# Second layer's MLP in 13 blocks of 512 rows and 9 of 256, alternately

**Profile.** The page is one execution under the profiler, slowest core; times in us unless marked ns, Lnnn a source line. Parts: engine busy times, 40 slices in busy tenths (PEclk is TensorE's granted clock), DMA queues, the critical chain, the costliest instruction groups (busy, mean ns, idle before and its releaser), DMA issues. The chain is left out here.

```text
span 1690.3 us, 37660 instructions
## 1 busy us (share of the span) xinstructions
PE 1561.1 (92%) x15112; PEld 1419.2 (84%) x15112; DVE 1045.4 (62%) x2514; ACT 692.7 (41%) x1639; POOL 448.9 (27%) x459
## 2 busy tenths in 40 slices
PE   7999999967999996999999995499999999999993
PEld 4799999956888985999999985389898889898982
DVE  4478778764776766677777764255555555555551
ACT  4466656643343433566555641122222222222220
POOL 1121111110110102012333225223444434434442
PEclk9999999988999997999999985699999999999997
DMA  7256667744566642133333344657868788677745
GB/s 241 40 153 171 177 183 199 196 147 137 188 209 216 220 128 71 44 86 100 110 98 101 100 146 170 215 172 254 262 221 270 216 250 262 208 268 238 246 116 143
DMA packets 134288, 294.62 MB, mean 174 GB/s; under 512 B 20689, under 2 KB 94521, under 8 KB 129122
## 3 DMA queue, kind: packets, MB, share of 16 engines
q1 hardware_dynamic: 116450, 260.15, 48.6%
q0 software_dynamic: 17664, 32.06, 8.6%
HBM read 218.11 MB, written 78.77 MB: 176 GB/s over the span
## 5 line engine op out<-in xcount | busy, mean ns | idle before, releaser
L292 PE MATMUL scores<-hs,up 128*128 128x512 f32 (+1 forms) x1701 | 439.6, 398 | 4.0 <-DVE hs L1541 4.0
L292 PEld LDWEIGHTS scores<-hs,up 128*128 128x128 f32 (+1 forms) x1701 | 308.8, 189 | 60.8 <-DVE hs L1541 5.0
L1524 ACT ACTIVATE gel<-scores,bup 128x512 f32<-128x512 f32 x171 | 117.8, 689 | 420.5 <-PE scores L292 420.5
L1621 DVE CAST gelu_hi<-gel 128x512 fp32r<-128x512 f32 x243 | 108.2, 445 | 290.4 <-ACT gel L1524 289.7
L292 PE MATMUL gemm<-hs,wqk 128*128 128x256 f32 (+1 forms) x1792 | 246.4, 289 | 5.6 <-ACT qkT L804 3.3
L292 PEld LDWEIGHTS gemm<-hs,wqk 128*128 128x128 f32 (+1 forms) x1792 | 225.8, 193 | 9.6 <-ACT qkT L804 4.5
L1689 PE MATMUL probT_ps<-dn,gelu_hi 128*128 128x288 f32 x972 | 207.7, 302 | 1.0 <-DVE y L1564 1.0
L1689 PE MATMUL gemm<-dn,gelu_hi 128*128 128x288 f32 x972 | 201.0, 295 | 0.0
L1689 PEld LDWEIGHTS probT_ps<-dn,gelu_hi 128*128 128x128 f32 x972 | 163.9, 189 | 16.7 <-issue 1.4
L1473 POOL DMA_INDIRECT total<-y,idx x76 | 128.6, 1692 | 178.2 <-DVE y L1575 161.2
L1623 DVE TENSOR_TENSOR gelu_lo<-gel,gelu_hi 128x512 fp32r<-128x512 f32 x243 | 168.6, 694 | 8.4
(11 more groups left out here) (182 smaller groups left out, 2481.7 us busy)
## 6 DMA issues: line engine op xcount, KB each, us to landing
dn<-dn_d SPq DMA_DIRECT2D x19, 2736.0 KB, 10.1
up<-up_d SPq DMA_DIRECT2D x19, 2304.0 KB, 9.0
rows<-blank SPq DMA_DIRECT2D x33, 588.0 KB
moda_bc<-mod_a SPq DMA_DIRECT2D x64, 288.0 KB
modf_bc<-mod_f SPq DMA_DIRECT2D x64, 288.0 KB, 7.2
htok<-rows SPq DMA_DIRECT2D x19, 588.0 KB, 12.4
gate_bc<-gate_a SPq DMA_DIRECT2D x64, 144.0 KB
up_d<-up SPq DMA_DIRECT2D x8, 1152.0 KB, 5.6
```

The costliest lines, as they stand in the source:

```text
L292: mm = pe.matmul(dst, stationary(a, rows), moving(b, rows), start=(n == 0), stop=(n == len(PAIRS) - 1))
L1524: act.activation(gel[n % 3][:, :], up_ps[n % 2], ACT.Gelu_apprx_tanh, bias=bias[:, m:m + 1]).then_inc(gelu_sb[l], 1)
L1621: dve.tensor_copy(gelu_hi[n % 3][:, :], gel[n % 3][:, :]).then_inc(g_hi[l], 1)
```

**Starting point.**

| | before |
|---|---|
| median of 3 runs | 1691.71 us |
| the profiled execution's own time | 1691.96 us |
| its span | 1690.3 us |
| TensorE matmul (PE) busy | 1561.1 us, 92% |
| TensorE weight load (PEld) busy | 1419.2 us, 84% |
| VectorE (DVE) busy | 1045.4 us, 62% |
| ScalarE (ACT) busy | 692.7 us, 41% |
| GpSimd (POOL) busy | 448.9 us, 27% |
| mean granted TensorE clock | 0.952 |

**Task.**

```python
def _L1_cond_ref(x, c, ...):                      # x (64, 64, 288) = 4096 tokens
    mod = silu(c) @ w_adaln + b_adaln
    sh_msa, sc_msa, g_msa, sh_mlp, sc_mlp, g_mlp = jnp.split(mod, 6, axis=-1)
    x = x + g_msa[:, None, :] * attention(modulate(ln(x), sh_msa, sc_msa))
    xf = modulate(ln(x), sh_mlp, sc_mlp).reshape(-1, 288)
    topk_logits, topk_idx = jax.lax.top_k(xf @ w_gate, 2)          # 4 experts
    gates = softmax(topk_logits)
    cw = jnp.sum(one_hot(topk_idx, 4) * gates[..., None], axis=1)
    hmid = gelu(einsum('tc,ech->eth', xf, w1) + b1[:, None, :])    # 288 -> 1152
    eo = einsum('eth,ehc->etc', hmid, w2) + b2[:, None, :]         # 1152 -> 288
    return x + g_mlp[:, None, :] * einsum('te,etc->tc', cw, eo).reshape(x.shape)
```

**Patch.** The second layer's MLP has 22 blocks in place of 19: 13 of four tiles (512 rows) and 9 of two (256 rows). They come in the order small, large, small, large (eight pairs), then five large ones, then the last small one: 35 pairs of tiles in place of 38. An expert's region holds first its large blocks and then its small ones, so regions are 4608 rows apart in place of 4096, and the table is worked out by about ten more short VectorE operations. Every operation of the MLP takes the columns of its block's tiles only. GpSimd gathers the gates of block b + 1 after the rows of block b - 1 are scattered, into two buffers by turns (the second one is `modf_bc`, which the MLP has no other use for). `total` is copied to `out` once the rows of all but the last three blocks are added; the rows of those three are added to `out` itself, after the copy. In the last block each tile is weighed right after its bias.

```diff
+LARGE, SMALLB = 13, 9
+STRIDE = TOKENS + MB
+SLOT_BLOCKS = EXPERTS * STRIDE // MB + 1
...
+ENTRY = [x for k in range(8) for x in (LARGE + k, k)] + list(range(8, LARGE)) + [LARGE + 8]
+TILES_OF = ([4] * (TOKENS // MB), [4 if e < LARGE else 2 for e in ENTRY])
+MLP_BLOCKS = tuple(len(t) for t in TILES_OF)
+TILES_TO = tuple([sum(t[:b]) for b in range(len(t) + 1)] for t in TILES_OF)
+LATE = 3
...
+        def gates_of(b, t):
+            return modf_bc[:, t // 2, t % 2 * D:(t % 2 + 1) * D] if b % 2 else gate_bc[:, t, :]
...
-                        sp.wait_ge(add_done, 64 * nblk)
+                        sp.wait_ge(add_done, 16 * to[nblk - LATE])
                         for q in range(4):
                             rs = slice(q * TOKENS // 4, (q + 1) * TOKENS // 4)
                             sp.dma_start(out[rs, :], total[rs, :]).then_inc(out_done, 16)
                         sp.wait_ge(out_done, 64)
+                        sp.wait_ge(add_done, 16 * to[nblk])
...
                     def fetch_gates(b):
                         pool.wait_ge(idx_done, b + 1)
-                        ge(pool, z_gate[l], 4 * b)
-                        for t in range(4):
+                        ge(pool, z_gate[l], to[max(0, b - 1)])
+                        for t in range(tiles[b]):
...
                     def add_rows(b):
-                        for t in range(4):
-                            pool.wait_ge(z_gate[l], 4 * b + t + 1)
...
+                        late = b >= nblk - LATE
+                        if b == nblk - LATE:
+                            pool.wait_ge(out_done, 64)
+                        for t in range(tiles[b]):
+                            pool.wait_ge(z_gate[l], to[b] + t + 1)
...
                     power(0)
+                    fetch_gates(0)
                     for b in range(nblk):
                         if b:
                             add_rows(b - 1)
-                        fetch_gates(b)
                         if b + 1 < nblk:
                             power(b + 1)
+                            fetch_gates(b + 1)
                     add_rows(nblk - 1)
...
-                        act.activation(gel[n % 3][:, :], up_ps[n % 2], ACT.Gelu_apprx_tanh, bias=bias[:, m:m + 1]).then_inc(gelu_sb[l], 1)
+                        cols = slice(0, tiles[b] * P)
+                        act.activation(gel[n % 3][:, cols], up_ps[n % 2][:, cols], ACT.Gelu_apprx_tanh, bias=bias[:, m:m + 1]).then_inc(gelu_sb[l], 1)
...
                     def row_logits(b):
...
-                        ge(dve, add_done, 64 * (b - 1))
+                        ge(dve, add_done, 16 * to[max(0, b - 1)])
...
-                        seven(pe, up_ps[n % 2], lambda s, r: up[i][0:r, s, m * P:(m + 1) * P],
-                              lambda s, r: hs[b % 2][0:r, s, :], True).then_inc(f1_mm[l], 1)
+                        cols = slice(0, tiles[b] * P)
+                        seven(pe, up_ps[n % 2][:, cols], lambda s, r: up[i][0:r, s, m * P:(m + 1) * P],
+                              lambda s, r: hs[b % 2][0:r, s, cols], True).then_inc(f1_mm[l], 1)
...
-                        for t in range(4):
+                        for t in range(tiles[b]):
                             ts = slice(t * P, (t + 1) * P)
```

More of the change, by code:

```diff
@@ L30 @@
 MB = 4 * P
-MLP_BLOCKS = (TOKENS // MB, 2 * TOKENS // MB + EXPERTS - 1)
-SLOT_BLOCKS = EXPERTS * TOKENS // MB + 1
+LARGE, SMALLB = 13, 9
+STRIDE = TOKENS + MB
+SLOT_BLOCKS = EXPERTS * STRIDE // MB + 1
+UNIT = 2 * P
+NBLK = LARGE + SMALLB
+ENTRY = [x for k in range(8) for x in (LARGE + k, k)] + list(range(8, LARGE)) + [LARGE + 8]
+assert sorted(ENTRY) == list(range(NBLK))
+TILES_OF = ([4] * (TOKENS // MB), [4 if e < LARGE else 2 for e in ENTRY])
+MLP_BLOCKS = tuple(len(t) for t in TILES_OF)
+TILES_TO = tuple([sum(t[:b]) for b in range(len(t) + 1)] for t in TILES_OF)
+LATE = 3
 H0 = EXPERTS + 2
@@ L120, in build @@
         pos = sb("pos", [P, 2, TILES], I32)
-        NBLK = MLP_BLOCKS[1]
-        steps_of = sb("steps_of", [P, 7])
-        jminus = sb("jminus", [P, NBLK, 3])
+        steps_of = sb("steps_of", [P, 2, 8])
         jidx = sb("jidx", [P, NBLK])
[L126 to L132, removed]
+        etri = sb("etri", [P, EXPERTS, EXPERTS])
+        more = sb("more", [P, EXPERTS, 8])
+        nfull = sb("nfull", [P, EXPERTS])
+        pre = sb("pre", [P, EXPERTS, EXPERTS])
+        ends = sb("ends", [P, EXPERTS + 1])
+        nlarge = sb("nlarge", [P, EXPERTS])
+        left = sb("left", [P, EXPERTS])
+        nsmall = sb("nsmall", [P, EXPERTS])
+        sends = sb("sends", [P, EXPERTS])
+        bounds = sb("bounds", [P, NBLK, 3])
+        behind = sb("behind", [P, LARGE, EXPERTS])
+        nbehind = sb("nbehind", [P, LARGE])
+        unused = sb("unused", [P, SMALLB])
         reached = sb("reached", [P, NBLK, 5])
         eidx = sb("eidx", [P, NBLK])
-        base_of = beats[:, :, :, :].rearrange("p t i j -> p (t i j)")[:, 0:3 * NBLK].rearrange("p (j e) -> p j e", e=3)
         kidx = sb("kidx", [P, NBLK])
@@ L469, in route_constants @@
             pool.memset(etri[:, :, :], 1.0).then_inc(route_const, 1)
+            pool.memset(ends[:, 0:1], 0.0).then_inc(route_const, 1)
+            pool.memset(ends[:, EXPERTS:EXPERTS + 1], float(LARGE)).then_inc(route_const, 1)
             pool.memset(reached[:, :, 0:1], 1.0).then_inc(route_const, 1)
@@ L472, in route_constants @@
             pool.memset(euler[:, :, :], 2.718281828459045).then_inc(route_const, 1)
-            n = 6
+            n = 8
             pool.wait_ge(route_const, n)
@@ L476, in route_constants @@
             triangle(below[:, :, :], [[1, EXPERTS], [-1, EXPERTS]], -1, 0)
-            triangle(etri[:, :, :], [[1, 3], [-1, EXPERTS]], 0, 0)
+            triangle(etri[:, :, :], [[1, EXPERTS], [-1, EXPERTS]], 0, 0)
             n += 3
             ramp(n, rank_of[:, :, :], [[1, 2], [1, EXPERTS]], 1 - EXPERTS)
[L480 to L484, removed]
+            ramp(n + 1, region[:, :], [[STRIDE, EXPERTS]], 0)
+            ramp(n + 2, steps_of[:, 0, :], [[MB, 8]], MB)
+            ramp(n + 3, steps_of[:, 1, :], [[UNIT, 8]], 0)
+            ramp(n + 4, jidx[:, 0:LARGE], [[1, LARGE]], 0)
+            ramp(n + 5, jidx[:, LARGE:NBLK], [[1, SMALLB]], 0)
             ramp(n + 6, ids[:, :, 0], [[P, TILES]], 0, 1)
@@ L970, in link2 @@
                             dve.wait_ge(table_step, done[0])
[L971 to L979, removed]
+                        cnt, counts = count_ps, [P, EXPERTS, 8]
+                        large, small = slice(0, LARGE), slice(LARGE, NBLK)
@@ new lines, in block_table @@
+                        link2(dve.tensor_tensor(more[:, :, :], cnt.unsqueeze(2).to_broadcast(counts),
+                                                steps_of[:, 0, :].unsqueeze(1).to_broadcast(counts), ALU.is_ge))
+                        link2(dve.tensor_reduce(out=nfull[:, :], in_=more[:, :, :], axis=AX.X, op=ALU.add))
+                        link2(dve.tensor_tensor(pre[:, 0:3, :], nfull[:, :].unsqueeze(1).to_broadcast([P, 3, EXPERTS]), etri[:, 0:3, :], ALU.mult))
+                        link2(dve.tensor_reduce(out=ends[:, 1:EXPERTS], in_=pre[:, 0:3, :], axis=AX.X, op=ALU.add))
@@ new lines, in block_table @@
+                        link2(dve.tensor_scalar(ends[:, 1:EXPERTS], ends[:, 1:EXPERTS], float(LARGE), None, ALU.min))
+                        link2(dve.tensor_tensor(nlarge[:, :], ends[:, 1:EXPERTS + 1], ends[:, 0:EXPERTS], ALU.subtract))
+                        link2(dve.scalar_tensor_tensor(out=left[:, :], in0=nlarge[:, :], scalar=-float(MB), in1=cnt,
+                                                       op0=ALU.mult, op1=ALU.add))
+                        link2(dve.tensor_tensor(more[:, :, :], left[:, :].unsqueeze(2).to_broadcast(counts),
+                                                steps_of[:, 1, :].unsqueeze(1).to_broadcast(counts), ALU.is_gt))
@@ new lines, in block_table @@
+                        link2(dve.tensor_reduce(out=nsmall[:, :], in_=more[:, :, :], axis=AX.X, op=ALU.add))
+                        link2(dve.tensor_scalar(nsmall[:, 0:1], nsmall[:, 0:1], 1.0, None, ALU.max))
+                        link2(dve.tensor_tensor(pre[:, :, :], nsmall[:, :].unsqueeze(1).to_broadcast([P, EXPERTS, EXPERTS]), etri[:, :, :], ALU.mult))
+                        link2(dve.tensor_reduce(out=sends[:, :], in_=pre[:, :, :], axis=AX.X, op=ALU.add))
+                        link2(dve.tensor_copy(bounds[:, large, :], ends[:, 1:EXPERTS].unsqueeze(1).to_broadcast([P, LARGE, 3])))
@@ L980, in block_table @@
+                        link2(dve.tensor_copy(bounds[:, small, :], sends[:, 0:3].unsqueeze(1).to_broadcast([P, SMALLB, 3])))
+                        link2(dve.tensor_tensor(reached[:, :, 1:4], jidx[:, :].unsqueeze(2).to_broadcast([P, NBLK, 3]),
+                                                bounds[:, :, :], ALU.is_ge))
                         link2(dve.tensor_reduce(out=eidx[:, :], in_=reached[:, :, 1:4], axis=AX.X, op=ALU.add))
```

(103 more changed lines are left out.)

48 lines of the change are left out of this document (20 added, 28 removed).

**Effect.** The edit cost 2.3% of the run time.

The kernel after takes 1731.88 us, median of 4 runs (1729.20 to 1737.22), against 1692.01 us before (median of 4): a ratio of 1.023, 95% interval 1.0206 to 1.0255. It is about 40 us slower.

The account below looks back on a forecast made before the run. TensorE, busy 577 of 578 us in the MLP, was taken as the bound. From 1691.7 us, about 51 for ideal and end came off and 20 for scatter waits went on: about 1660 us, range 1638 to 1682.

Parts of the forecast that it names:

- the size of that wait: In row_logits of small blocks: VectorE waits about 4.5 us for scatters; eight places at 2 to 3 us cost 20 us.
- a shorter head: Ahead of the MLP: the shorter head gives 1.5 us.
- Half-wide blocks: In the MLP: 13 large blocks at 30.4 us and nine small at 16.3 take 542 us against 578, 36 less.
- A small chunk: In a small block: seven up products at 0.13 us and six down products at 0.141 take 1.76 us.
- The weights of a large block, loaded during a small one: Weight loads in the MLP: these should arrive just in time; no cost was given.
- The prediction's way to slower: Weights and scatters share transfer engines (0.73 busy); every small block stretches from 16.3 to 23 us, about 1700 us; slower 0.06.
- The copy beside the last three blocks: At the end: 17 us of copy go beside the last blocks; holding back block 19's scatters gives back perhaps 7.
- the prediction's 10 us: At the end: the copy's 17 us saved, less the perhaps 7 us given back by held scatters.

**Why the prediction was wrong.**

It forecast 1660 us, 32 us faster; the kernel is 40 us slower.

**The main cause.** In each of the seven small blocks that follow a large one, VectorE has to prepare the next block's weights over row indices that the large block's four scatters still use. It stops until they have landed, 14.2 us on average (99.6 us in seven places), and TensorE, which has two chunks in hand, stands still for 11.0 us behind it: 77.2 us, and 88.9 with an eighth stop near the end. Giving the indices a third buffer, which takes away this wait alone, brought the kernel from 1.023 to 1.0045 of before, 1700.7 us; giving the weighed rows a second buffer as well brought it to 0.9748, 1652.5 us, with the rest of the change untouched and the scatters as slow as ever (16 to 21 us for the four).

**The step that failed** is the size of that wait. The prediction named the mechanism, and sized it: scatters take 13.8 us as before, VectorE waits 4.5 us, TensorE loses 2 to 3 us in each of eight places, 20 us in all. Measured in the seven places, on average: the scatters take 18.9 us, VectorE reaches the wait 4.8 us behind the first scatter and not 9, so it waits 14.2 us, of which TensorE's two chunks hide 3.2; with the stop near the end, 88.9 us. Three things were missed:

- The gates are now gathered a block ahead, and the prediction did not price that. The gather is issued with a block's up weights, while before it fell into a gap between loads; one landing took a median of 9.0 us against 3.1. GpSimd waits for it before it scatters, which set the scatters back 3.4 us in one place followed closely. That left the last of them 0.5 us ahead of the next up load, and it took 14.0 us. With the gather alone put back the kernel took 1698.3 us, 1.0019 of before. Then four of the seven places went as predicted: the last scatter took 8.1 to 8.7 us and TensorE stopped 1.8 to 2.5 us. In the other three the last scatter still took 14.8 to 15.7 us and TensorE stopped 8.6 to 9.5, 36.0 us in all seven, so the old order alone does not make the small blocks pay.
- Transfers were judged by their mean share. It hardly rose (0.73 to 0.75), but in the place followed closely it was 0.91 or more for 25 us around the small block and 0.02 behind them. With the weight loads cut to 64 columns, four scatters took 10.1 us, VectorE waited 1.8, TensorE had only the one stop of the copy, and the kernel took 1642.5 us (one run). So the wait costs what it does because of the loads beside it.
- A stop costs more than its length: the granted clock fell to 0.50 in it, and over the first 3.5 us of work behind it was 0.55 on average, about 1.6 us lost (an estimate from these two numbers).

**The account, from the two profiled executions.** From the first up product to the last down product the MLP takes 639.8 us against 578.9. The kernel without the weight loads, less its one stop of 7.0 us, shows what the smaller blocks take nearly undisturbed: 546.0 - 7.0 = 539.0 us, 39.9 less than before. Then 578.9 - 39.9 + 88.9 of stops leaves 11.9 us, for which the lower clock behind the eight stops is the likely reason, at 1.5 us each, close to the 1.6 of the one place. The end of the span is 18.0 us shorter (10.5 against 28.5) and the MLP starts 2.1 us later: 60.9 - 18.0 + 2.1 = 45.0 us, the difference of the spans. The start moved by more than that between runs of kernels that differ only behind it (1077.4 to 1088.4), so the 2.1 us are not read, and the 1.5 us that the prediction gave to a shorter head are shown by no run.

**What was right.** Half-wide blocks do save their rows: 36 us were forecast, 39.9 measured in the one run without the weight loads. A small chunk takes 1.61 us, not 1.76: seven up products of 256 columns 0.82 us and six down products 0.79. The weights of a large block, loaded during a small one, do arrive in time: with the index and row buffers deepened TensorE never waited for them. The prediction's way to slower (every small block stretched to 23 us, 1700 us) had the right culprits, weights and scatters on the same transfer engines, but still too small a size and only 6% of the chances.

**The end.** The copy beside the last three blocks was to take 17 us off and give back about 7. The end got 18.0 us shorter, but the next block's scatters waited 27.7 us for the copy, and TensorE stopped 11.7 us behind them. With the copy put back at the end the kernel took 1726.8 us, 1.0173 of before (1.0116 to 1.0230): no gain from the move can be measured, and the prediction's 10 us were not there.

What stays open: how the 34 us that the gather alone moves divide between the scatters' earlier start and the loads that the gather no longer runs beside; the runs changed both at once. And why, with the gather put back, the last scatter took 8.1 to 8.7 us in four places and 14.8 to 15.7 in three, issued 4.0 to 4.4 us ahead of the next up load in all of them.

**What to carry to other kernels.**

Making a stage shorter shortens the time that everything hidden beside it has. List, for each reuse wait (indices, rows, gates), how long the transfer before it takes and whether it still fits the shortest stage; deepen those buffers together with the change, for one buffer more only uncovers the next wait (here 1701 us with one of them, 1652 with both). A prefetch by an engine that waits for its landing is not free: it stands ahead of the next useful transfer, and where it is issued beside a large load it can be slow (here 9.0 us against 3.1).

**What the runs showed of the hardware.**

A gather of 128 gate rows landed in a median of 3.1 to 3.3 us in the kernel without most of its weight loads, and in 9.0 to 9.1 in the changed kernel, which issues it with a load. A scatter with addition of 128 rows took 4.1 us (at most 4.9) without the loads, 7.8 (at most 9.4) in the kernel before and 8.0 (at most 14.2) in the changed one. The down weights landed in a median of 10.0 us before and 12.4 after. The Trainium skill, DMA: Bandwidth & Descriptors, section Queues, rings and completion order, says that a transfer engine takes the queues it has work for in turn, a packet at a time. The traces agree in so far as a small transfer neither waits for the whole of a large load on another queue nor goes untouched by it: a gather issued 0.15 us behind a load of 2304 KB landed 9.1 us after its issue, the load 10.4 us after its own. How the turns are dealt no run here shows.
